# Moving the preparation of a later stage's weights between experts on GpSimd

### What does this kernel compute?

```python
for e in range(NUM_EXPERTS):
    mid = jax.nn.gelu(flat @ exp_W1[e] + exp_b1[e], approximate=False)
    y_e = mid @ exp_W2[e] + exp_b2[e]
    out = out + w_full[:, e:e + 1] * y_e
```

### Which lines change?

The table that places the six groups is another:

```diff
-    CUTS_AFTER = {2: (0,), 3: (1,), 4: (2,), 5: (3,), 7: (4, 5)}
+    CUTS_AFTER = {1: (0,), 2: (1,), 3: (2,), 5: (3,), 6: (4,), 7: (5,)}
```

### What did one profiled run look like?

The page is one execution under the profiler, slowest core; times in us unless marked ns, Lnnn a source line. Parts: engine busy times, 40 slices in busy tenths (PEclk is TensorE's granted clock), DMA queues, the critical chain, the costliest instruction groups (busy, mean ns, idle before and its releaser), DMA issues. The chain is left out here.

```text
span 622.8 us, 14700 instructions; the slowest of 8 cores (618.2 to 622.8 us)
## 1 busy us (share of the span) xinstructions
PE 584.1 (94%) x5522; PEld 362.6 (58%) x5522; DVE 492.2 (79%) x1508; ACT 435.9 (70%) x728; POOL 252.3 (41%) x259
## 2 busy tenths in 40 slices
PE   5899999999999999999999999979998999889996
PEld 2455555445555555555555554467686787468794
DVE  6568888998888888988886577667789999887563
ACT  3865666458787788787878865747978788576613
POOL 4143467930666766556640002360139633110000
PEclk9999999999999999999999998979999999999999
DMA  5313556212444334544432237730192401000000
GB/s 143 119 35 112 199 186 179 79 30 72 130 149 148 122 122 124 152 152 130 134 106 66 65 92 151 136 101 2 28 320 67 136 34 35 1 2 1 2 1 10
DMA packets 66736, 60.26 MB, mean 97 GB/s; under 512 B 20786, under 2 KB 56393, under 8 KB 66537
## 3 DMA queue, kind: packets, MB, share of 16 engines
q1 hardware_dynamic: 66665, 59.32, 32.6%
HBM read 37.40 MB, written 21.46 MB: 95 GB/s over the span
## 5 line engine op out<-in xcount | busy, mean ns | idle before, releaser
L872 ACT ACTIVATE h_probs<-h_b_ps 128x1024 f32<-128x1024 f32 (+7 forms) x256 | 210.9, 838 | 100.5 <-PE h_b_ps L1099 57.0
L1070 PE MATMUL h_a_ps<-ks,q 96*128 96x512 bf16 (+3 forms) x544 | 158.3, 327 | 2.2 <-DVE h_part_max L919 0.9
L919 DVE TENSOR_REDUCE h_part_max<-h_a_ps 128x1 f32<-128x512 f32 (+4 forms) x320 | 151.5, 501 | 7.9 <-PE h_a_ps L1070 7.9
L899 DVE TENSOR_REDUCE h_part_max<-h_a_ps 128x1 f32<-128x512 f32 (+1 forms) x192 | 101.5, 553 | 40.6 <-PE h_a_ps L1070 20.3
L1168 PE MATMUL h_o_ps<-h_probs,vs 128*32 128x256 f32 (+7 forms) x1280 | 112.6, 311 | 0.3
L1108 PE MATMUL h_b_ps<-q,ks 99*128 99x128 bf16 (+2 forms) x448 | 89.8, 287 | 0.0
L1070 PEld LDWEIGHTS h_a_ps<-ks,q 96*128 96x128 bf16 x544 | 47.7, 97 | 67.8 <-DVE h_part_max L919 30.9
L913 DVE CUSTOM_DVE_ANT_0 h_near<-h_a_ps,rel_rows 128x160 f32<-128x160 f32 (+2 forms) x160 | 48.8, 305 | 17.8 <-PE h_a_ps L1070 17.7
L1661 DVE TENSOR_TENSOR e_mid_pair<-e_mid,e_mid_pair 128x512 fp32r<-128x512 f32 x64 | 55.6, 914 | 6.0 <-ACT e_mid_pair L1546 5.4
L1168 PEld LDWEIGHTS h_o_ps<-h_probs,vs 128*32 128x32 f32 x1280 | 46.5, 109 | 20.7 <-ACT h_probs L872 8.4
L1097 PE MATMUL h_b_ps<-q,ks 99*128 99x512 bf16 (+1 forms) x192 | 52.7, 332 | 4.5 <-DMA q<-h_neg_maxT 3.4
(11 more groups left out here) (347 smaller groups left out, 1056.0 us busy)
## 6 DMA issues: line engine op xcount, KB each, us to landing
rel_rows<-rel SPq DMA_DIRECT2D x16, 768.0 KB, 4.8
window<-h_win SPq DMA_DIRECT2D x16, 768.0 KB, 3.6
rel<-by_distance SPq DMA_DIRECT2D x8, 520.0 KB, 4.8
e_w<-in_exp_w SPq DMA_DIRECT2D x16, 256.0 KB, 4.1
by_distance<-gates SPq DMA_DIRECT2D x8, 512.0 KB, 4.3
by_distance<-window SPq DMA_DIRECT2D x8, 504.0 KB, 6.0
by_distance<-in_mats SPq DMA_DIRECT2D x1, 2647.5 KB, 14.3
split<-h_win SPq DMA_DIRECT2D x3, 768.0 KB, 4.5
```

Source lines behind the costliest of these rows:

```text
L872: nc.scalar.activation(probs[:, j, lo:S], b_ps[j % 2][:, lo:S], ACT.Exp).then_inc(exp_done, 1)
L899: last = nc.vector.tensor_reduce(parts[:, hf:hf + 1], ps[:, 0:hi - lo], AX.X, ALU.max)
L919: last = nc.vector.tensor_reduce(parts[:, part:part + 1], ps[:, a - lo:b - lo], AX.X, ALU.max)
L1070: last = nc.tensor.matmul(ps[:, a - lo:b - lo], lhs, ks[0:AROWS, u, kind, a:b], start=(m == 0), stop=False, skip_group_check=True)
```

### How fast was the old version?

| | us |
|---|---|
| median of 3 runs (lowest, highest) | 626.51 (625.1, 639.92) |
| the profiled execution | 624.48 |
| its span on the slowest core, core 3 | 622.8 |
| TensorE busy in the span | 584.1 (94%) |
| VectorE busy | 492.2 (79%) |
| ScalarE busy | 435.9 (70%) |
| GpSimd busy | 252.3 (41%) |

### What did the forecast say?

It took TensorE as the bound in the expert stage. On core 3, 8.99 - 0.5 + 2.3 - 3.0 + 0.2 = +8.0 gave 632.5 or 634.5 us; it predicted the middle, 633.5 us, range 628 to 639.

### What happened to the run time?

The edit cost 1.2% of the run time.

The changed kernel takes 632.66 us (median of 5 runs, 632.22 at the least), the kernel before 625.95 (median of 5, 625.1 at the least). Executions in which the cores of one die ran at a lower granted clock and ended later, as some do with either kernel, are left out of the ratios, and where a profile is of such an execution, stretches are read on the other die. The ratio is 1.0121, with a 95% interval of 1.0103 to 1.0138. That is about 7.6 us slower (6.7 between the two medians), where +8.0 on the span and 633.5 us in all was forecast. Another core ends last now, core 1 in place of core 3.

A forecast was written before the change was run, and what follows sets the result against it.

The forecast's parts named there:

- The wait of group 0: GpSimd behind expert 1: group 0 waits for the load, so unit 4's hidden layer starts later, +8.99 us on core 3.
- The load itself: Large load of linear-stage weights: expert 4's 512 KB no longer run beside it, -0.5 us, 2.8 at most.
- The clock: TensorE from unit 4: granted clock falls to half speed after the idleness, +2.3 us, ends 0 and 2.7.
- what comes back: Units 4 to 9: VectorE's lateness beside GpSimd's burst nearly all goes, -3.0 us on core 3, -4.5 on core 0.
- I count it in full, since TensorE is the bound: TensorE from unit 4: the reason given for charging the clock's whole +2.3 us.
- Groups 4 and the others: GpSimd behind expert 6 and later: a second three-pair burst +0.6, a shorter last burst -0.4, together +0.2 us.
- the 8 to 10 us named for it: Sign: TensorE has one wait of 8 to 10 us for GpSimd ahead of unit 4's hidden layer.
- no wait of 2 us at unit 6: Sign: TensorE's wait for late VectorE at unit 6, 2.06 us before the change, is gone.
- the stretch of "about 30": Sign: from unit 4's to unit 9's hidden layer takes about 30 us on core 3 (27.65 + 2.3).
- A: Rival, units 4 to 9: VectorE late by 3.3 us again, clock costs 2.7; +11.9, 636.4 to 638.4 us; 13%.
- B: Rival: the load lands sooner on the cores that end last; +4.7, about 629.2 to 631.2 us; 12%.
- C: Rival: load in before unit 4 needs w1, so TensorE doesn't stop; -3.1, about 621 to 623 us; 2%.

The follow-up runs named there:

- three-group run: Changed kernel with the load issued sooner, groups 0, 1 and 2 behind expert 1 and held until the gates are computed, none behind experts 2 and 3: ratio 0.9977.
- group 0 behind the gates: Changed kernel with the load issued sooner and group 0 held until VectorE has computed the gates: ratio 0.9996 against the kernel before.

### Why was the prediction right, and where it wasn't?

- *The wait of group 0, +8.99.* It is +9.08 on the core that ends last, and 6.4 to 9.1 over the cores. This is the cause, and the only one that the runs show: group 0 alone moved costs the whole, group 0 alone put back saves it, and with the load early it costs nothing. The two copies that I took at 3.81 took 3.91, undisturbed because VectorE had run dry.
- *The load itself, -0.5.* Mis-sized. Over the cores the load takes 12.7 us in the mean (11.5 to 14.3), where it took 14.1 (11.8 to 15.8), so 1.3 less; but on the core that ends last it takes 14.3, as on the last core before, and the term is nothing there. On cores 3 and 0, the two that it was worked out for, the load took 13.1 and 12.7 us in place of 14.3 and 15.8. The rows of core 1:

```profile
by_distance<-in_mats SPq DMA_DIRECT2D x1, 2647.5 KB, 14.3
...
448.62 0.43 SPq L1458 DMA_DIRECT2D by_distance<-in_mats  x1
```

- *The clock, +2.3, and what comes back, -3.0.* As an account of what happens both came out: the stretch from 4 to 9 is 30.07, which is TensorE's own 27.65 and 2.4 of half speed, with none of the 3.3 of lateness left; -0.7 was forecast for the two, -0.90 measured. The step that failed is the reason that I gave for the price, "I count it in full, since TensorE is the bound". The two terms aren't independent. The return of 3 us exists only because half speed gives VectorE its time: at full speed the stretch is 29.45, so 1.5 come back and not 3, and the clock alone is worth 0.6 us on core 1 and at most 1.2. The prediction gave the two terms ends of their own, 0 to 2.7 and 0 to 3.3, as if they could move apart; with this table of groups, a clock at full speed together with the whole return occurs in none of the runs.
- *Groups 4 and the others, +0.2.* The stretch from 9 to 15 takes 34.26 for 34.25 and the output of the last unit 9.84 for 9.84, so nothing.
- *Not foreseen: +0.62 in the rest of the span* (last section), which also comes and goes without the change, and -0.65 by the start of the core that ends last.

The total is closer than its terms, and that is luck. The terms missed by +0.6 (the wait and the load together), -0.2, -0.2, +0.6 and -0.65, which come to about 0.2. And the forecast was worked out for cores 3 and 0, at +8.0 and +7.9 of span; they grew by 5.5 and 3.4. Core 1, for which nothing was worked out, grew by 10.4 and ended last. The row of core 3, with a wait just under the 8 to 10 us named for it:

```profile
465.44 4.48 PE L1842 MATMUL e_bank<-e_h2T_pair,e_w_pair 128*128 128x512 f32 x12 [7.79 <-POOL e_w_pair L1470]
```

The places that the prediction named are there on core 1: 41 us of idleness ahead of group 0, a wait of 8.92, a clock of 0.50 for about 5 us, no wait of 2 us at unit 6, and 30.07 for the stretch of "about 30" (29.48 on core 3). Of the rivals, A (nothing comes back) falls, as no lateness is left from unit 4 to unit 9. B (an earlier landing) came true in part for the cores that had ended last, and they don't end last now. Its size, and the argument against C, compare the clock times of core 2 and core 3, although core 2 had begun the experts 4.1 us sooner: of the 6.7 us between their landings only 2.5 belong to the load (11.8 and 14.3 us). C (the load is in time) didn't happen, but the runs with the early load show its first half, no stop. The return was not the 3.3 us worked out there: the stretch from 4 to 9 is 29.3 in place of 30.97, 1.7 us less, and the times say 3.0 in one run and 0.2 in the other. By the rule of the Trainium skill ("SBUF — State Buffer", section "SBUF: two separate sides"), that the second of VectorE and GpSimd waits out the other's whole instruction, a unit beside GpSimd would take 8.9 us, an estimate. The measurement decides against that figure once more: in the run with all groups at the end, the step from 510.32 to 518.16 is 7.84 us.

### What carries over to other kernels?

Work that is put into an engine's queue "where there is time" brings its waits along. Ask what it waits for and what stands behind it, before asking how long it takes: here 1.9 us of work with a wait for a DMA stopped TensorE for 9, and the cure was to issue the DMA sooner, with which the same order costs nothing. A price for a stop and a price for the lateness that the stop removes must not be taken from different assumptions; make one schedule for each speed of the engine and take one of them.

### What did the runs show of the hardware that I had not expected?

A small VectorE operation pays for a whole GpSimd instruction. The same operation on 128x64 takes 0.23 us alone (440.32 in the three-group run, where its line is L1679) and 1.34 us beside a GpSimd subtraction of 1.29 us (440.99 in the run with the load issued sooner, L1678). In proportion that is more than what a long stretch pays, four subtractions of 2.50 us that take 5.41.

The same wait drops the clock in one core and not in another. At the end of the stage TensorE waits 1.90 to 1.94 us for VectorE on every core of the kernel before and of the changed one. On core 1 of the changed kernel, the 8 matmuls behind it then took 5.29 us at a granted clock of 0.50:

```profile
543.03 0.66 PE L1871 MATMUL e_bank<-ident,e_sumT 128*128 128x128 f32 x4 [1.92 <-DVE e_sumT L1714]
543.53 5.29 PE L1878 MATMUL e_bank<-mats,ident 128*128 128x512 f32 x8
...
545.00:547.00 2.00, 2.00 (x4) 0.90 (x3) 1.83 (x10) 1.75 (x2) 0.00 (x0) 0.50 0.00 0
```

On core 3 of the kernel before, after the same wait, 3.60 us:

```profile
535.45 0.66 PE L1871 MATMUL e_bank<-ident,e_sumT 128*128 128x128 f32 x4 [1.92 <-DVE e_sumT L1714]
535.95 3.60 PE L1878 MATMUL e_bank<-mats,ident 128*128 128x512 f32 x8
```

This makes the rest of the span 89.8 in place of 89.2 us. It is so on six of eight cores in the changed kernel's profile, on none in that of before, on three with group 0 put back and on seven with group 0 behind the gates. With only the load of the kernel before issued sooner it is five. So it doesn't follow the edits; what decides it is not shown. It is 0.6 us that a comparison of two profiles must leave out.
